# A graph network block: column sums over the drawn edges' 240 columns, and slots' factors found in the first graph layer

### What is the reference?

```python
def _gcn_norm(row, col, n):
    deg = segment_sum(ones(row.shape[0]), row, num_segments=n)
    dinv = where(deg > 0, deg ** (-0.5), 0.0)
    val = dinv[row]
    cdeg = segment_sum(val, col, num_segments=n)
    cinv = where(cdeg > 0, cdeg ** (-0.5), 0.0)
    return val * cinv[col]

def _gcn_conv(x, W, b, row, col, val, n):
    h = x @ W
    msg = val[:, None] * h[col]
    return segment_sum(msg, row, num_segments=n) + b

for W, b in ((W0, b0), (W1, b1), (W2, b2)):
    x = relu(_gcn_conv(x, W, b, row, col, _gcn_norm(row, col, n), n))
```

### What was edited?

The sums run over the 240 columns of the list of drawn edges in place of the 391 tiles of slots. The first stage keeps, for each column, the row number of the edge's source and the tile and lane of its destination. GpSimd fetches the 128 source factors of a column from `dinv_dram` with an indirect DMA into one of 8 buffers; the row numbers are copied out 4 columns at a time. DVE makes both one-hots, and the lane's is multiplied by the fetched factor in the same instruction. ACT has no part in it. The slots' factors are found in the first of the two graph layers: its `pick` is the compare times the `near` row, and its sum goes to `slot_dinv`, which the later layers read as before.

```diff
@@ first stage
+ch.link(V.scalar_tensor_tensor(key1[:], src_tile[:], float(P), src_lane[:], ALU.mult, ALU.add))
+ch.link(V.tensor_scalar(key1[:], key1[:], float(NP - 1), None, ALU.min))
+ch.link(V.tensor_copy(slot_edge_src[:], key1[:]))
 part(key1[:], bits, ALU.logical_shift_right, 22, ALU.bitwise_and, 511)
+ch.link(V.tensor_scalar(key2[:], real[:], -1.0, -1000.0, ALU.add, ALU.mult))
+ch.link(V.scalar_tensor_tensor(slot_edge_tile[:], key1[:], -2.0, key2[:], ALU.add, ALU.add))
...
-part(key2[:], bits, ALU.logical_shift_right, 15, ALU.bitwise_and, P - 1)
+part(slot_edge_lane[:], bits, ALU.logical_shift_right, 15, ALU.bitwise_and, P - 1)
@@ column sums, gpsimd
-for t in steps(pool, 0, NT, 4):
-    b = t.slot(4)
-    if t.reused(4):
-        wait_apart(pool, lane_scaled, t.plus(-3).n, c.passed)
-    nc.gpsimd.tensor_copy(lane_col[:, b:b + 1], slot_lane[:, bass.ds(t.n, 1)]).then_inc(lane_col_made, 1)
-    wait_apart(pool, lane_col_made, t.n + 1, c.passed)
-    nc.gpsimd.tensor_scalar(lane_hot[:, b, :], iota[:, :P], lane_col[:, b:b + 1], None,
-                            ALU.is_equal).then_inc(lane_hot_made, 1)
+set_out_rows = row_setter(nc, pool, column, slot_edge_src, col_ready, KC, c.passed)
+for t in steps(pool, 0, KC, RING, buffers=RING):
+    b, r = t.slot(V8), t.slot(RING)
+    if t.reused(V8):
+        wait_apart(pool, hots, t.plus(1 - V8).n, c.passed)
+    if t.at % ROWS == 0:
+        set_out_rows(t)
+    nc.gpsimd.indirect_dma_start(
+        out=value[b][:], out_offset=None, in_=dinv_dram[:, :],
+        in_offset=bass.IndirectOffsetOnAxis(ap=column[:, r:r + 1], axis=0)).then_inc(got[b], 16)
@@ column sums, scalar: the 391 scalings of the lane's one-hot go
-nc.scalar.activation(hot_lane[:, j, :], lane_hot[:, j, :], ACT.Copy,
-                     scale=slot_value[:, g.slot(2), j:j + 1]).then_inc(lane_scaled, 1)
@@ column sums, tensor
-for t in steps(pe, 0, NT, 4):
+for t in steps(pe, 0, KC, 4):
     pe.wait_ge(hots, t.n + 1)
-    pe.wait_ge(lane_scaled, t.n + 1)
     add_column(t.slot(4)).then_inc(summed, 1)
@@ column sums, vector: slot_values and keep_values go
+def slot_matrices(t):
+    b, q = t.slot(4), t.slot(V8)
+    if t.reused(4):
+        dve.wait_ge(summed, t.plus(-3).n)
+    V.tensor_scalar(hot_tile[:, b, :], iota[:, :NT], slot_edge_tile[:, bass.ds(t.n, 1)], None,
+                    ALU.is_equal).then_inc(tile_made, 1)
+    dve.wait_ge(got[q], t.uses(V8) * 16 + 16)
+    dve.wait_ge(tile_made, t.n + 1)
+    V.tensor_scalar(hot_lane[:, b, :], iota[:, :P], slot_edge_lane[:, bass.ds(t.n, 1)],
+                    value[q][:], ALU.is_equal, ALU.mult).then_inc(hots, 1)
@@ column sums, sync: the 98 loads of near go; graph_layer, for l == 0 alone
+def load_near(t):
+    if t.at % NEAR == 0:
+        b, m = t.slot(2 * NEAR) // NEAR, NEAR if t.g is not None else min(NEAR, NT - t.at)
+        if t.reused(2 * NEAR):
+            sp.wait_ge(picks, t.plus(-NEAR).n)
+        sp.dma_start(near[:, b, 0:m * P],
+                     flat[bass.ds(t.n * P, m * P)].partition_broadcast(P)).then_inc(near_in[b], 16)
-for t in steps(sp, -6, NT, B, end=NT, ahead=6):
+for t in steps(sp, -8, NT, 2 * NEAR, end=NT, ahead=8, buffers=2 * NEAR):
     at(t, 6, load_own)
     at(t, 0, store_y)
+    if find:
+        at(t, 8, load_near)
@@ graph_layer, vector, for l == 0 alone
+q, j = t.slot(2 * NEAR) // NEAR, t.slot(NEAR)
+dve.wait_ge(near_in[q], t.uses(2 * NEAR) * 16 + 16)
+V.scalar_tensor_tensor(pick[:, b, :], iota[:, :P], k["slot_node"][:, bass.ds(t.n, 1)],
+                       near[:, q, j * P:(j + 1) * P], ALU.is_equal, ALU.mult,
+                       accum_out=k["slot_dinv"][:, bass.ds(t.n, 1)]).then_inc(picks, 1)
```

More of the change, by code:

```diff
@@ L134, in wait_apart, with row_setter, set_out_rows @@
     eng.sem_inc(passed, 1)
+AHEAD, ROWS, RING, NEAR = 8, 4, 16, 4
+def row_setter(nc, pool, row, slot_row, row_made, NT, passed):
+    def set_out_rows(t):
+        r, n = t.slot(RING), min(ROWS, NT - t.at) if t.g is None else ROWS
+        nc.gpsimd.tensor_copy(row[:, r:r + n], slot_row[:, bass.ds(t.n, n)]).then_inc(row_made, 1)
+        done = t.at // ROWS + 1 if t.g is None else t.g * (t.unroll // ROWS) + t.at // ROWS + 1
+        wait_apart(pool, row_made, done, passed)
+    return set_out_rows
 def spread(ap, shape_ap):
@@ L250, in gnn_ffn @@
         clipped_src = sb("clipped_src", [P, KE])
+        slot_edge_src = sb("slot_edge_src", [P, KC], I32)
+        slot_edge_tile = sb("slot_edge_tile", [P, KC])
+        slot_edge_lane = sb("slot_edge_lane", [P, KC])
         edge = sb("edge", [P, KE])
@@ L594, in _ @@
                     ch.link(V.scalar_tensor_tensor(key1[:], key1[:], 1.0, part_f[:], ALU.add, ALU.add))
-                    part(key2[:], bits, ALU.logical_shift_right, 15, ALU.bitwise_and, P - 1)
+                    part(slot_edge_lane[:], bits, ALU.logical_shift_right, 15, ALU.bitwise_and, P - 1)
                     part(part_f[:], bits, ALU.bitwise_and, 31)
-                    ch.link(V.scalar_tensor_tensor(key2[:], key2[:], 32.0, part_f[:], ALU.mult, ALU.add))
+                    ch.link(V.scalar_tensor_tensor(key2[:], slot_edge_lane[:], 32.0, part_f[:], ALU.mult, ALU.add))
                     ch.mark(V.tensor_scalar(key2[:], key2[:], -2048.0, None, ALU.add))
@@ L698, in gnn_ffn @@
         with Phase(nc) as c:
-            G = 4
-            NG = -(-NT // G)
+            V8 = 8
             dst_tile = sb("dst_tile", [P, KE], c=c)
@@ L705, in gnn_ffn @@
             scratch_i = sb("scratch_i2", [P, KE], I32, c)
-            column = sb("column", [P, 4], I32, c)
-            value = [sb(f"value{i}", [P, 1], c=c) for i in range(4)]
+            column = sb("column", [P, RING], I32, c)
+            value = [sb(f"value{i}", [P, 1], c=c) for i in range(V8)]
             hot_tile = sb("hot_tile32", [P, 4, NT], c=c)
             hot_lane = sb("hot_lane32", [P, 4, P], c=c)
-            lane_hot = sb("slot_lane_hot", [P, 4, P], c=c)
-            lane_col = sb("slot_lane_col", [P, 4], c=c)
             zero = sb("zero32", [P, P], c=c)
@@ L717, in gnn_ffn @@
             by_tile = sb("by_tile", [P, -(-NT // P), P], c=c)
-            near = sb("near", [P, 4, G * P], c=c)
-            picked = sb("picked_dinv", [P, 2, G, P], c=c)
-            slot_value = sb("slot_value", [P, 2, G], c=c)
             ps_sum = ps("ps_sum", [P, NT], c=c)
@@ L737, in gnn_ffn @@
             col_ready = sem("column_copied", c)
-            got = [sem(f"value_in{i}", c) for i in range(4)]
+            got = [sem(f"value_in{i}", c) for i in range(V8)]
+            tile_made = sem("tile32_made", c)
             hots = sem("hot32_made", c)
-            lane_col_made = sem("slot_lane_col_made", c)
-            lane_hot_made = sem("slot_lane_hot_made", c)
-            lane_scaled = sem("slot_lane_scaled", c)
             summed = sem("column_summed", c)
             cdone = sem("cdeg_done", c)
-            near_in = [sem(f"near_in{i}", c) for i in range(4)]
-            value_made = sem("value_made", c)
-            value_kept = sem("value_kept", c)
             closed = sem("sums_closed", c)
@@ L752, in gnn_ffn @@
             CH = [(k, min(P, NT - k)) for k in range(0, NT, P)]
-            def tiles(g):
-                return G if g.g is not None or g.at < NG - 1 else NT - (NG - 1) * G
             with nc.Block() as block:
@@ L771, in _ @@
                     with pool.If(flagged(pool, overflow_i) < 1):
-                        for t in steps(pool, 0, NT, 4):
-                            b = t.slot(4)
-                            if t.reused(4):
-                                wait_apart(pool, lane_scaled, t.plus(-3).n, c.passed)
-                            nc.gpsimd.tensor_copy(lane_col[:, b:b + 1],
-                                                  slot_lane[:, bass.ds(t.n, 1)]).then_inc(lane_col_made, 1)
-                            wait_apart(pool, lane_col_made, t.n + 1, c.passed)
-                            nc.gpsimd.tensor_scalar(lane_hot[:, b, :], iota[:, :P], lane_col[:, b:b + 1], None,
-                                                    ALU.is_equal).then_inc(lane_hot_made, 1)
+                        set_out_rows = row_setter(nc, pool, column, slot_edge_src, col_ready, KC, c.passed)
[8 more added lines that the diff above has]
+                                in_offset=bass.IndirectOffsetOnAxis(ap=column[:, r:r + 1], axis=0)).then_inc(got[b], 16)
                 @block.scalar
@@ L845, in _ @@
                     V.memset(zero[:], 0.0).then_inc(zeroed, 1)
-                    ch.link(V.memset(slot_dinv[:], 0.0))
                     def inverse_root(of, link):
@@ L924, in _ @@
                         root_of_degree(och)
-                        V.memset(picked[:], 0.0).then_inc(ready, 1)
+                        V.memset(scratch[:, 0:1], 0.0).then_inc(ready, 1)
                         for t in steps(dve, 0, KE, 4):
@@ L935, in _ @@
                         root_of_degree(sch)
[L936 to L945, removed]
```

(25 more changed lines are left out.)

### What does the profiler show before the change?

The page is one execution under the profiler, slowest core; times in us unless marked ns, Lnnn a source line. Parts: engine busy times, 40 slices in busy tenths (PEclk is TensorE's granted clock), DMA queues, the critical chain, the costliest instruction groups (busy, mean ns, idle before and its releaser), DMA issues. The chain is left out here.

```text
span 5059.2 us, 130677 instructions
## 1 busy us (share of the span) xinstructions
PE 4675.5 (92%) x26692; PEld 3817.6 (75%) x26692; DVE 3708.6 (73%) x11356; ACT 2457.3 (49%) x9976; POOL 2256.3 (45%) x3759
## 2 busy tenths in 40 slices
PE   1896777799899998999979999999999998899999
PEld 1332222688788887888868888888888886899999
DVE  5998666777466665666658888888888886677777
ACT  0001333466444433434438888888888885233333
POOL 0564888322276665766654444444444442000000
PEclk9998999899999999999989999999999998899999
DMA  1000212577577776777755555555555553788888
GB/s 26 0 0 27 60 60 58 180 243 241 176 211 211 209 209 177 212 209 211 211 169 175 174 176 176 174 174 175 174 175 176 174 174 104 240 278 280 281 280 261
DMA packets 788408, 875.74 MB, mean 173 GB/s; under 512 B 103448, under 2 KB 656177, under 8 KB 788356
## 3 DMA queue, kind: packets, MB, share of 16 engines
q1 hardware_dynamic: 680436, 746.75, 46.7%
q0 software_dynamic: 56304, 77.18, 6.6%
q10 hardware_dynamic: 51616, 51.26, 3.1%
HBM read 592.60 MB, written 358.90 MB: 188 GB/s over the span
## 5 line engine op out<-in xcount | busy, mean ns | idle before, releaser
L1379 POOL DMA_INDIRECT others<-features,row x782 | 799.7, 1023 | 375.5 <-PE ps_sum L1403 172.4
L1769 ACT ACTIVATE ex<-ps_log,nmx 128x64 f32<-128x64 f32 x3128 | 934.7, 325 | 49.2 <-DVE nmx L1712 1.3
L1464 ACT ACTIVATE hT<-ps_sum,gbT 128x128 f32<-128x128 f32 x1564 | 490.6, 365 | 768.2 <-PE ps_sum L1403 747.1
L1413 PE MATMUL ps_out<-gw_sb,hT 128*128 128x256 f32 x3128 | 805.2, 380 | 0.0
L1643 PE MATMUL ps_tok<-xn,w 128*128 128x257 f32 x3128 | 741.5, 380 | 0.6 <-DVE w L1725 0.6
L1769 ACT ACTIVATION_READ_ACCUMULATOR ex<-ps_log,nmx 128x1 f32 x3128 | 680.9, 218 | 0.0
L1447 DVE TENSOR_SCALAR y<-ps_out,cinv 128x256 f32<-128x256 f32 x782 | 378.4, 484 | 402.6 <-PE ps_out L1413 401.4
L1643 PEld LDWEIGHTS ps_tok<-xn,w 128*128 128x128 f32 x3128 | 593.0, 190 | 84.7 <-DVE w L1725 1.3
L1403 PE MATMUL ps_sum<-pick,others 128*128 128x128 f32 x3128 | 571.5, 278 | 9.7 <-DMA others<-features,row 9.7
L1413 PEld LDWEIGHTS ps_out<-gw_sb,hT 128*128 128x128 f32 x3128 | 535.8, 191 | 40.8 <-issue 0.4
L1592 POOL DMA_INDIRECT others<-features,row x391 | 433.1, 1108 | 177.6 <-POOL row L1309 87.2
(11 more groups left out here) (309 smaller groups left out, 10419.1 us busy)
## 6 DMA issues: line engine op xcount, KB each, us to landing
own<-features SPq DMA_DIRECT2D x1173, 128.0 KB
features<-y SPq DMA_DIRECT2D x782, 128.0 KB
slice_weights<-w SPq DMA_DIRECT2D x391, 256.0 KB, 2.1
o_w<-slice_weights SPq DMA_DIRECT2D x195, 512.0 KB
x_rows<-y SPq DMA_DIRECT2D x391, 128.0 KB
xres<-in_x SPq DMA_DIRECT2D x390, 128.0 KB
o_x<-x_rows SPq DMA_DIRECT2D x195, 256.0 KB
out<-o_o SPq DMA_DIRECT2D x195, 256.0 KB
```

Of the source, the lines that this page charges most:

```text
L1379: nc.gpsimd.indirect_dma_start(out=others[b][:], out_offset=None, in_=source[0:NT * P, :], in_offset=bass.IndirectOffsetOnAxis(ap=row[:, r ...
L1413: last = nc.tensor.matmul(ps_out[b], hT[:, q, f * P:(f + 1) * P], k["w"][:, f, :], start=(f == 0), stop=(f == FC - 1))
L1464: last = nc.scalar.activation(hT[:, q, part], ps_sum[q][:, part], ACT.Relu, bias=k["bT"][:, f:f + 1])
L1769: nc.scalar.activation(ex[:, b, part], ps_log[b][:, part], ACT.Exp, bias=nmx[:, b, h:h + 1], accum_out=tot[:, b, h:h + 1]).then_inc(exp_do ...
```

### How long did it take before?

| | |
|---|---|
| time, median of 3 | 5057.7 us |
| profiled execution: its own time, its span | 5061.21 us, 5059.2 us |
| PE busy | 4675.5 us (92%) |
| DVE busy | 3708.6 us (73%) |
| ACT busy | 2457.3 us (49%) |
| POOL busy | 2256.3 us (45%) |
| column sums, first to last `ps_sum<-hot_tile,hot_lane` | 478.8 to 902.7 us |

### Faster or slower?

The edit saved 0.7% of the run time.

The kernel takes 5022.95 us (median of 4 runs, 5018.08 to 5023.77) against 5057.87 us before (4 runs): ratio 0.993, 95% interval 0.9918 to 0.9942, 35 us less. The prediction was 5004 us with a range of 4965 to 5040. The profiled execution took 5018.08 us, its span is 5016.3 us. It is the quickest of the four, so the spans differ by 43 us where the medians differ by 35.

A forecast was written before the change was run, and what follows sets the result against it. POOL was taken to pace the column sums before and after, and PE to bound the first graph layer. 5057.7 - 60 (sums) + 1 (short instructions) + 5 (late rows) = 5004 us, range 4965 to 5040.

The forecast's parts named there:

- The pace of the sums: Column sums: POOL paces before and after, 391 one-hots 425 us, 240 fetches at 1.51 us 362 us; 60 us saved.
- The broadcasts in the first layer: First graph layer, bound by PE: broadcasts raise the DMA share from 0.73 to 0.88, tight but not full; 5 us allowed.
- late rows: First graph layer: 5 us allowed for rows that come late once the broadcasts are added.
- the longer turn of DVE: First graph layer: the accumulator read adds 0.08 us per tile to DVE, which at 68.02 of 100 us has room.
- its strongest rival: First graph layer: broadcasts hold up `own` and fetched rows, 0.2 us per tile, 78 us, about 5077 us; slower given 0.07.
- The short instructions: Those added to the first stage and those removed from the end nearly cancel: +1 us.

### Why the time fell by 35 us and not by 54

The kernel became faster because POOL paces the column sums and has 240 fetches to make there, one each 1.43 us, in place of 391 one-hots, one each 1.09 us; that stage went from 447.8 to 371.0 us, 76.8 us less. The first graph layer gave back 45.3 us (635.1 to 680.4), mostly because `own`, the load of the tile's own rows of features, often arrives late when it is issued behind a broadcast of the node factors. The rest of the difference comes from stages that the change leaves alone.

**The pace of the sums.** It was forecast that POOL paces the stage before and after, that a fetch of one number per row costs what the layers' fetch of 256 costs, and that PE and DVE hide: 1.51 us per column and 60 us saved. The mechanism held, at the full clock, with PE busy 64 and DVE 50 of 100 us, and with DVE waiting for the fetched factors before 238 of 240 columns. The pitch was 1.43 us: the fetch holds POOL 0.94 us in place of 1.00, the next follows 1.24 to 1.28 us after the last in place of 1.32, and the gap after the copy of row numbers is 0.81 us in place of 0.87. 240 times 0.08 us makes 19 us of further gain, close to the 17 by which the stage beat the forecast.

**The broadcasts in the first layer.** This is the step that failed. It was argued that the share of the DMA engines, 0.73, and 0.15 more for the broadcasts would be tight but not full, and 5 us were allowed for late rows; it cost 45. The share itself was near enough (0.83 once nothing waited), but it says how much the engines carry, not how soon one load arrives. The layer's `own` was used 4.1 us after its issue before, with nearly no wait; behind one broadcast it was used 4.8 us after issue and kept DVE waiting 0.63 us. Over 400 us of the layer it was awaited 40 times for 25.8 us, against 2 times and 0.5 us before, and 37 of the 40 fell on a load right behind a broadcast. With the layer's search for the factors taken out the layer took 633 us, with the broadcasts loaded only at the start 642, and with all of them in place and `own` loaded one tile earlier 640, at a higher share (0.83) and a higher rate (248 GB/s against 235). The whole kernel then took 4979 us. So some 38 to 40 of the 47 us between 680 and 633 belong to the late load; the rest is most likely the longer turn of DVE, which had been taken to hide. The forecast named this mechanism as its strongest rival, at 0.2 us per tile for 78 us; it came at 45.3 / 391 = 0.12 us.

Why `own` is late behind a broadcast is settled in part. Its place behind the broadcast in SyncE's queue is not needed for it: with the broadcasts on ACT's queue it was still awaited 43 times for 38.1 us in 400 us, and the awaited loads that followed a broadcast were used 5.5 us after issue. (ACT then also stopped ahead of each broadcast, and the layer took 697 us.) In the Trainium skill, DMA: Bandwidth & Descriptors, Issuing engines are not separate DMA queues, DMAs of all issuing engines "will ultimately run on the same 16 DMA engines and interleave with each other"; by that rule a queue of its own would not have freed `own`, and these waits agree. Whether the size of one burst matters stays open. With a quarter of the bytes four times as often `own` was awaited 96 times for 52.2 us, and the layer took 699 us; but the awaited loads were then used 4.2 us after issue in place of 4.7, and SyncE, with three DMAs to issue per tile in 1.60 us, issued them later. The runs leave the broadcasts' use of shared DMA engines as the likely cause, which is not shown; the size of the pieces, their number and their common source address were not separated.

**The short instructions.** +1 us was forecast for the few instructions that the first stage gains. The stage ahead of the sums grew by 1.6 us, but it grew by 1.8 us as well in the kernel before with nothing but three unused tiles reserved, so the growth cannot be put down to the added instructions.

**What was not in the sum.** The change keeps three new tiles of 960 bytes per partition in SBUF. Reserved in the kernel before, and unused, they alone, in one run, took its span from 5059.2 to 5042.7 us, 16.5 us less: 9.9 in the last product, 4.1 in the first layer, 3.3 in the last layer and attention, and the rest in small parts with either sign. Against that kernel the change's span is 26.4 us shorter, which is 76.5 saved in the sums, 49.4 given back in the layer and +0.7 elsewhere. Placement and the faster fetch came to the aid of a forecast that was too low on the broadcasts. That the sum landed within 19 us of the time is in part luck, by errors of opposite sign: 16.5 too little saved in the sums, 44.4 too little paid in the layer, and 16.5 of placement not seen, which by the spans makes 11 too low. The medians put it at 19, since the profiled execution was 5 us quicker than the median and the profiled one before 3 us slower.

### What carries over to other kernels?

When transfers move into a stage that has DMA engines to spare, compare the lead of each load that is already there with the time from its issue to its use, beside the share; a load that has no slack in its lead turned into a wait here at a share of 0.76 to 0.81, and one more tile of lead won it back (40 us, for four more buffers). An added DMA also delays what the same engine issues behind it (here 0.54 us). Count the stage that receives the work as carefully as the one that loses it. A new persistent tile moves all that lies behind it, so compare untouched stages before a difference of 0.3% is put down to the edit, and reserve the tile in the old kernel to see its share.

### What did the runs show of the hardware that was not expected?

- TensorE's pace changed with where tiles lie in SBUF. With everything behind one point moved by 2880 bytes per partition, matmuls of 256 columns followed each other every 0.117 us in place of 0.120, PE busy all the time and at the full clock in both, and the stage took 722.1 us in place of 732.0. Whether it is TensorE's own operands or other tiles that matter, and which has to lie where, was not tried.
- An indirect fetch of 128 single numbers holds POOL 0.94 us where one of 128 rows of 1 KB holds it 1.00 us: 256 times the bytes for 0.06 us more. The fetch of rows also has a check of its bounds, which the other lacks; the two were not separated.
- The same broadcast bytes in pieces of 512 bytes, four times as many DMAs, made the layer 19 us longer (699.1 against 680.4 us) than in pieces of 2048; three issues per tile on SyncE's queue took 1.60 us then.
